# The next pair's tokens split in five steps between the units, and its key products moved to the pair's end

## What was changed

VectorE's split of the next pair's tokens, one function with three parts after units 15, 16 and 17, becomes five parts after units 7, 9, 11, 13 and 15; the first four work on the 512 tokens of the pair and the fifth on the 128 border tokens. The three key products (five matmuls each) of the next pair leave the head of the pair's body: the first is issued at step 20, behind the last query product, the other two after the last values and ahead of the wait for the projection. Those of the first pair follow its queries, ahead of the loop. The arithmetic is the same.

```diff
@@ -178,8 +178,8 @@
 
         a_q, a_k, a_v, a_qraw, a_ka, a_kb, a_ve, a_kae, a_rel, a_qa = (
             sem(n) for n in ("a_q", "a_k", "a_v", "a_qraw", "a_ka", "a_kb", "a_ve", "a_kae", "a_rel", "a_qa"))
-        a_qw, a_qb, a_xw = (
-            sem(n) for n in ("a_qw", "a_qb", "a_xw"))
+        a_qw, a_qb, a_xw, a_hi = (
+            sem(n) for n in ("a_qw", "a_qb", "a_xw", "a_hi"))
 
         a_s, a_nm, a_p, a_t, a_pta, a_o, a_own, a_on = (
             sem(n) for n in ("a_s", "a_nm", "a_p", "a_t", "a_pta", "a_o", "a_own", "a_on"))
@@ -536,6 +536,33 @@
             V.tensor_copy(identb[:], ident[:]).then_inc(setup_dve, 1)
 
 
+            def tokens_split(it, nxt, part):
+
+                if part == 0:
+
+                    dve.wait_ge(a_v, 3 * it + 4)
+                    dve.wait_ge(ln_xt, 2 * it + 3)
+                    V.tensor_copy(xs[:, 0, 0:N], xt[:, 0, 0:N]).then_inc(a_hi, 1)
+                if part == 1:
+                    dve.wait_ge(a_hi, 2 * it + 1)
+                    V.tensor_tensor(xs[:, 1, 0:N], xt[:, 0, 0:N], xs[:, 0, 0:N].bitcast(F32), ALU.subtract)
+                if part == 2:
+                    dve.wait_ge(ln_xt, 2 * it + 4)
+                    V.tensor_copy(xs[:, 2, 0:N], xt[:, 1, 0:N]).then_inc(ln_hi, 1)
+                if part == 3:
+                    dve.wait_ge(ln_hi, it + 2)
+                    last = V.tensor_tensor(xs[R1:P, 2, 0:N], xt[R1:P, 1, 0:N], xs[R1:P, 2, 0:N].bitcast(F32), ALU.subtract)
+                    if not nxt:
+                        last.then_inc(ln_split, 1)
+                if part == 4 and nxt:
+                    dve.wait_ge(ln_xt_e, it + 2)
+                    V.tensor_copy(xs[:, 0, N:N + P], xt[:, 0, N:])
+                    V.tensor_copy(xs[:, 2, N:N + P], xt[:, 1, N:]).then_inc(a_hi, 1)
+                    dve.wait_ge(a_hi, 2 * it + 2)
+                    V.tensor_tensor(xs[:, 1, N:N + P], xt[:, 0, N:], xs[:, 0, N:N + P].bitcast(F32), ALU.subtract)
+                    V.tensor_tensor(xs[R1:P, 2, N:N + P], xt[R1:P, 1, N:], xs[R1:P, 2, N:N + P].bitcast(F32), ALU.subtract)\
+                        .then_inc(ln_split, 1)
+
             def body_a(it, nxt):
 
 
@@ -619,8 +646,8 @@
                         front_scale(*front, range(0, 3), [(ln_tr_e, it + 1)])
                     if u == 3:
                         front_scale(*front, range(3, front[2]))
-                    if 15 <= u < 18:
-                        front_split(it + 1, front[2], (a_v, 3 * it + 4), parts=(u - 15,))
+                    if u in (7, 9, 11, 13, 15):
+                        tokens_split(it, nxt, u // 2 - 3)
                 residual(it, (6, 7), o_proj, it, o_res)
 
             loop(dve, body_a)
@@ -1020,9 +1047,11 @@
 
                 product(ps[:, g, :], (CQ + g * P, CQ + g * P + P), xcols(0, N)).then_inc(a_q, 1)
 
+            def keys_of(g):
+
+                product(ps[:, 3 + g, :], (CK + g * P, CK + g * P + P), xcols(0, N)).then_inc(a_k, 1)
+
             def body_a(it, nxt):
-                for g in range(G):
-                    product(ps[:, 3 + g, :], (CK + g * P, CK + g * P + P), xcols(0, N)).then_inc(a_k, 1)
 
                 pe.wait_ge(o_res, 1 + it * 2)
 
@@ -1091,6 +1120,10 @@
                         if u == UNITS:
                             pe.wait_ge(ln_split, it + 2)
                         queries(u - UNITS)
+                    if nxt and u == UNITS + 2:
+
+                        pe.wait_ge(a_p, base + UNITS)
+                        keys_of(0)
                     if u >= 4:
                         d, n = (u - 4) // 2, (u - 4) % 2
                         if n == 0:
@@ -1116,6 +1149,11 @@
                             pe.wait_ge(a_on, 1 + it * OUTS + u // 2 - 2)
                         front_turn_part(it + 1, u // 4 - 1, (ln_xt_e, it + 1))
 
+                if nxt:
+
+                    pe.wait_ge(a_pta, 1 + base + UNITS)
+                    for g in (1, 2):
+                        keys_of(g)
                 pe.wait_ge(a_on, 1 + it * OUTS + OUTS)
                 project(0, (6, 7))
 
@@ -1132,6 +1170,8 @@
             pe.wait_ge(ln_split, 1)
             for g in range(G):
                 queries(g)
+            for g in range(G):
+                keys_of(g)
 
             pe.wait_ge(setup_pool, 3)
             pe.wait_ge(setup_dve, 3)
```

## The program it belongs to

```python
h = layernorm(x, n1_w, n1_b)                     # WS = 14, NH = 12 heads of HD = 16
win, pad_hw = window_partition(h, WS)            # four windows of 14x14, three of them mostly padding
qkv = win.reshape(bw, N, DIM) @ qkv_w + qkv_b
q, k, v = ...                                    # (bw*NH, N, HD)
attn = einsum('bqc,bkc->bqk', q * scale, k)
attn = attn + rel_h[..., :, None] + rel_w[..., None, :]   # from q and the two position tables
attn = softmax(attn)
out = einsum('bqk,bkc->bqc', attn, v) ... @ proj_w + proj_b
x = shortcut + window_unpartition(out)
```

## Baseline

| | |
|---|---|
| median of 3 runs | 999.97 us (986.56 to 1002.3) |
| profiled execution | 1002.2 us, span 1000.5 us |
| TensorE matmul busy | 905.4 us (90%) |
| VectorE busy | 475.2 us (47%) |
| ScalarE busy | 460.2 us (46%) |
| GpSimd busy | 180.0 us (18%) |
| mean granted TensorE clock | 0.936 of full speed |
| line 217 (token products) waiting for VectorE's `xs` | 13.3 us |

### Profiler output for the unedited kernel

One profiled execution on the slowest core, in us unless ns is written; L12 is line 12 of the kernel. 1 busy time (PEld: TensorE's weight loads), 2 busy tenths in 40 slices (PEclk: granted clock), 3 DMA queues, 4 the chain that ended last, 5 costly groups with the idle time before them and its releaser, 6 DMA issues.

```text
span 1000.5 us, 14977 instructions
## 1 busy us (share of the span) xinstructions
PE 905.4 (90%) x5408; PEld 722.0 (72%) x5408; DVE 475.2 (47%) x1025; ACT 460.2 (46%) x927; POOL 180.0 (18%) x257
## 2 busy tenths in 40 slices
PE   2889979879889899999988899999999989998998
PEld 1765856666576577867776667997699859885898
DVE  4787587696686734342444564016400551045101
ACT  5776468368358534222423344334424332434423
POOL 3040031022000013230410034003400250004100
PEclk9899899979879989975779999999999999999999
DMA  7000000000000010000100020000000000000000
GB/s 184 1 26 12 1 18 18 0 10 21 0 1 1 2 35 10 22 22 10 32 2 10 11 101 1 1 1 16 0 0 0 16 0 0 0 16 1 1 1 16
DMA packets 12707, 15.44 MB, mean 15 GB/s; under 512 B 5312, under 2 KB 10560, under 8 KB 12544
## 3 DMA queue, kind: packets, MB, share of 16 engines
q1 hardware_dynamic: 10656, 9.46, 3.1%
q0 software_dynamic: 2016, 5.51, 2.0%
HBM read 13.39 MB, written 1.57 MB: 15 GB/s over the span
## 4 chain that ended last, share of the span: by engine, by line
PE 72%; DVE 16%; issue 6%; ACT 4%; DMA 1%; SPq 0%; DVEq 0%; POOL 0%; ACTq 0%; POOLq 0%
PE ps L217 20%; PE ps L1346 12%; PE ps L1274 6%; PE ps L1361 4%; PE ps L1086 4%; DVE area L269 4%; PE ps L1167 3%; PE ps L1009 3%; PE ps L989 3%; PE ps L1216 2%; PE ps L969 2%; DVE room L573 1%; ACT area L842 1%; PE ps L1126 1%; PE ps L1214 1%
## 5 line engine op out<-in xcount | busy, mean ns | idle before, releaser
L217 PE MATMUL ps<-xs,ws 128*128 128x512 f32 x460 | 136.0, 447 | 17.7 <-DVE xs L496 13.3
L1346 PE MATMUL ps<-area 128*128 128x192 f32 x768 | 127.4, 326 | 0.0
L1346 PEld LDWEIGHTS ps<-area 128*128 128x128 f32 x768 | 124.8, 190 | 2.1 <-issue 0.5
L217 PEld LDWEIGHTS ps<-xs,ws 128*128 128x128 f32 x460 | 95.2, 215 | 40.9 <-DVE xs L496 10.9
L217 PE MATMUL ps<-ws,wx 128*128 128x512 f32 x480 | 116.2, 397 | 1.3 <-DVE ws L723 1.3
L217 PEld LDWEIGHTS ps<-ws,wx 128*128 128x128 f32 x480 | 89.2, 188 | 22.7 <-DVE ws L723 3.0
L937 ACT ACTIVATE area<-ps,bcol 128x512 f32<-128x512 f32 x96 | 65.7, 688 | 86.7 <-PE ps L217 86.6
L734 DVE TENSOR_TENSOR area<-ps,area 128x384 f32<-128x384 f32 x32 | 17.9, 558 | 177.9 <-PE ps L1346 177.8
L842 ACT ACTIVATE area<-ps,nm 112x196 f32<-112x196 f32 (+1 forms) x240 | 85.6, 441 | 33.3 <-DVE nm L604 33.3
L604 DVE TENSOR_REDUCE nm<-ps 112x4 f32<-112x784 f32 (+1 forms) x72 | 62.9, 876 | 36.7 <-PE ps L989 27.6
L408 POOL TENSOR_TENSOR area<-area,dstat 128x512 f32<-128x512 f32 x32 | 32.9, 1040 | 261.3 <-DVE dstat L699 261.3
(11 more groups left out here) (161 smaller groups left out, 1464.5 us busy)
## 6 DMA issues: line engine op xcount, KB each, us to landing
stage<-in_wall POOLq DMA_DIRECT2D x42, 128.0 KB, 2.4
area<-in_w2e SPq DMA_DIRECT2D x1, 2304.0 KB, 8.5
out<-xres SPq DMA_DIRECT2D x4, 384.0 KB, 2.6
xres<-in_x SPq DMA_DIRECT2D x1, 1152.0 KB, 8.0
area<-in_wall SPq DMA_DIRECT2D x2, 512.0 KB, 5.7
area<-in_w2a SPq DMA_DIRECT2D x1, 576.0 KB, 3.6
room<-in_rel SPq DMA_DIRECT2D x4, 128.0 KB, 5.8
xres<-in_x SPq DMA_DIRECT2D x1, 384.0 KB, 3.1
```

What stands on the lines that cost most here:

```text
L217: last = mm(out_, l, r, start=n == 0, stop=n == len(pairs) - 1)
L1346: last = mm(ps[:, 4 + b, s * D:s * D + D], hTd[:, m, b * T + s * P:b * T + s * P + P], w2x[:, e * MC + m, :], start=m == 0, stop=m == MC - 1)
```

## On the chip

The kernel now needs 3.0% less time.

The changed kernel took 972.67 us (median of ten runs, 964.49 to 986.79) against 1000.84 us (986.35 to 1002.94) for the kernel before; the ratio is 0.970, with a 95% interval of 0.963 to 0.978. Executions of one kernel fall into groups (before near 986.4 and near 1001 us, after near 965 us and at 979 to 987 us), whose lower ones are 21.5 us apart, as much as the traces show in the stage that was changed; every ratio in this document is that of the means of the executions within 1.5% of each kernel's fastest, so it differs a little from the ratio of the medians.

A forecast was written before the change was run, and what follows sets the result against it. The prediction took a chain over the boundary between two pairs (keys, position terms, VectorE's position copies) as the bound. About 8 us, less 1.5, plus 2, gave 8 to 9 us: 991 us, range 978 to 1,000.

The forecast's parts named there:

- The boundary: From a pair's residual end to the next pair's position copies: keys leave the chain, some 8 us gained over three boundaries.
- Up to the projection: Ahead of the projection: keys cost TensorE about 4 us per pair, paid by two waits; takes back 0 to 3 us.
- The strongest way to the other side: Keys delay last values and projection by 4 us, split steps delay maxima some 0.5 us each; no boundary gain, 1,003 us.
- The last pair: In the last pair no keys follow and VectorE loses about 2 us of splitting in its tail: a 2 us gain.

## Afterwards

### Why the prediction had the right direction and less than half of the size

The gain has two causes, and the larger one, with the clock counted first, was not forecast: TensorE's clock. The change shortens the chain over the boundary between pairs, which was forecast. It also closes two idle gaps of TensorE at the end of each of the first three pairs, after which that engine's clock no longer falls to half there. The prediction reckoned with the order of the work alone: 8 to 9 us, and 991 us for the kernel, where 972.67 us was measured.

The first attention became 21.7 us shorter. Of these, 18.4 us lie in three stretches, each from a pair's eighth maximum (VectorE takes one per unit, 18 in a pair) over its projection and residual to the next pair's position copies on VectorE. A run of the kernel before with nothing moved, and only throwaway matmuls put into the two gaps, shows how much of that is clock:

| first three pairs, us | before | gaps filled | changed |
|---|---|---|---|
| first to eighth maximum (the same work in all) | 51.6 | 53.8 | 52.0 |
| eighth maximum to the residual's end | 131.8 | 123.6 | 122.1 |
| residual's end to the position copies | 17.8 | 14.8 | 9.0 |

In the last two rows the throwaway matmuls alone gained 11.2 us: that is the clock. The other 7 us are a remainder, put down to the order of the work. (Taken in the other sequence the shares would shift, since earlier work also fills gaps.) The whole stage became only 9.5 us shorter with the gaps filled. It gained 1.7 us in the setup, which the edit does not touch. It lost 2.2 us in the first row and 1.2 us in the last pair, both ahead of the eighth maximum, where the work is the same and the granted clock was 0.79 to 0.83 in that run, against 0.94, 0.97, 0.81 and 0.95 in the four pairs of the kernel before. Why the clock was lower there stays open, and so does whether the filling had a part in it.

**The boundary, forecast 8 us, measured 8.8 us.** The prediction said that VectorE's position copies would start right behind its 3.03 us of key evictions (its copies of the first key product out of the matmul's result), and they do: 3.0 us after the residual's end, where it was 6.1, 5.1 and 6.5 us. It called this a gain of order. With the gaps filled and no key moved, 3.0 us of the 8.8 were gained too, since the fifteen key matmuls then took 3.77 us at the third boundary, where they took 5.53 us before. The term had the right size because it was taken from the keys as they stood in the chain, slow clock included; part of it is the clock all the same.

**Up to the projection, forecast a loss of 0 to 3 us, measured a gain of 9.3 us.** This is the step that failed. The prediction set the added key products, 4 us per pair, against two waits of TensorE, 1.82 us ahead of the queries and 1.79 us ahead of the projection, and found the projection at its old place or later. It priced the waits by their length alone. Behind them TensorE ran partly at half its clock. From the last reciprocal to the residual the granted clock was 0.66, 0.75 and 0.70 in the three pairs, with groups of two projection matmuls 0.64 us apart. After the change the clock was 1.00 in all three, the groups 0.33 us apart, and the stretch took 5.8 us, where it was 7.5, 6.8 and 7.0 us. The throwaway matmuls alone brought 1.00 and 5.3 us. Behind the first of the two waits the fall did not come each time: the query product there took 2.19, 1.43 and 1.76 us in the three pairs, against 1.41 us after. Here are its rows of the first and third pair, from TensorE's timeline of the kernel before:

```profile
97.74 2.19 PE L217 MATMUL ps<-xs,ws 128*128 128x512 f32 x5 [1.82 <-DVE xs L496]
261.07 1.76 PE L217 MATMUL ps<-xs,ws 128*128 128x512 f32 x5 [1.82 <-DVE xs L496]
```

From the eighth maximum to the residual's end the throwaway matmuls gained 8.2 us, and the changed kernel 9.7 us. So the order alone brought about 1.5 us there, where a loss was forecast, and the clock, which the prediction put at nothing, 8.2 us (the 9.3 us count the start of the units too, where the changed kernel lost 0.4 us); the boundary's 3.0 us come on top of that. The trace of the kernel before had the rows for it: the projection's groups took 0.85 and 0.49 us, and the keys at 3.66 and 5.07 us were read as prices of the keys, when they are one price at different granted clocks. The Trainium skill, "TensorE: Matmul & The Clock Gate", section "What's actually happening", says that the throttled clock of 1.2 GHz is the default and that activity releases it to 2.4 GHz; the stretches agree, at 0.66 to 0.75 with the gaps idle and at 1.00 with them filled.

**The strongest way to the other side did not come.** It had the key products delay the last values by their whole 4 us at the lower clock, and steps of the split delay the maxima. With only the keys moved, the units from their eighth maximum on did grow, by 1.9 us in three pairs; with only the split moved they shrank by 9.3 us, and with both by 5.8 us. The steps of the split cost the chain next to nothing: in the second pair VectorE still idled 0.2 to 1.0 us ahead of the next maximum behind each of the first four, and the 17th of the 18 maxima came 24.0 us after the eighth, where it was 23.9 us. The last one came 26.0 us after it, where it was 26.6 us.

**The first pair, not in the sum.** Its key products moved ahead of the waits for the setup. The traces show 3.3 us there. With those products alone put back, the stage ended 1.7 us later. The rest of the 3.3 us is the clock in the profiled execution of the kernel before: the same fifteen key matmuls took 5.27 us there, at a granted clock of 0.68, and 3.7 us in three other kernels with the same order. Whether the kernel before does that in every execution, one trace does not tell.

**The last pair, forecast a gain of 2 us, measured 0.3 us.** The split did leave VectorE's tail, and from the eighth maximum to the end the pair took 37.7 us, where it was 39.2 us: a gain of 1.5 us. Ahead of the eighth maximum, in work that did not change, 1.2 us of that were lost again, at a granted clock of 0.83 against 0.95 before. The projection of this pair stands behind an idle gap and runs in the slow cadence in both kernels, behind 2.28 us before and 2.22 us after. Its rows, from TensorE's timeline of the changed kernel:

```profile
326.29 0.59 PE L1164 MATMUL ps<-wproj,area 128*128 128x192 f32 x2 [2.22 <-DVE area L619]
...
330.51 0.84 PE L1165 MATMUL ps<-wproj,area 65*128 65x192 f32 x2
```

No next pair's keys are there to fill the gap, so one kernel shows the same projection with the gap (0.84 us a group) and without it (0.49 us).

**How the parts add.** The split alone gained 12.7 us and the keys alone 12.7 us, 25.4 us together, of which both at once gave 21.7 us. Of the difference of 3.7 us, 1.9 us are the setup of the run with the split alone, where the work was that of the kernel before. In the three stretches from the eighth maximum to the position copies the split alone gained 12.5 us, the keys alone 10.7 us and both 18.4 us: 4.8 us less than the sum. Each run of one part has more of the clock there than the kernel before, and that can be won only once. How much of each part is clock was not separated further.

**The total.** The first attention explains 21.7 us, and the shortest executions are 21.9 us apart (986.35 and 964.49 us). The medians are 28.2 us apart. The third stage, with the same code, took 141.8 us at a granted clock of 0.78 in the profiled execution before and 125.4 us at 0.93 after; whether the change makes the low clock there rarer stays open.

### What to carry to other kernels

Price an idle gap of TensorE together with what follows it: look at the cadence of the same matmul behind the gap and elsewhere, and at the granted clock of the stretch, before the gap is booked at its own length. Work that must be done anyway and has its inputs early (here the next pair's keys) belongs into such a gap, even where it looks longer than the gap. Throwaway matmuls in the gaps are a cheap test of how much of a tail is clock: here they gave 11.2 of the 18.4 us at the pairs' ends. Compare such runs stretch by stretch and keep apart the stretches whose work is the same in both: here these differed by up to 2.7 us in three pairs, and the whole stage would have said 9.5 us.

### What the runs showed of the hardware that I had not expected

Two gaps of 1.8 us each, some 9 to 10 us apart and with matmuls between them, were followed by half clock in the projection of all three pairs before, with a granted clock of 0.66 to 0.75 from the last reciprocal to the residual. With the split alone moved, one gap of 1.79 us was followed by half clock in all three too, though later in the projection (0.74 to 0.78 over that stretch). With the keys alone moved, one gap of 1.82 us was followed by a fall at the first pair's end and by none at the other two. Forty-eight more matmuls made the stage 9.5 us shorter, 7.8 us of it behind the setup. At the start of the units, the same work of a full pair took 16.9 us at a granted clock of 0.94 to 0.97 and 17.7 to 18.8 us at 0.76 to 0.82, in different pairs of one kernel and in the same pair of different kernels; no run here shows what decides it. Kernels that differ only in the first stage also had different clocks in the third: 0.78 before and 0.93 after in the two profiled executions; no run here shows why.
